# Cross-attention over heads, rebuilt as a software pipeline with the head sum on GpSimd and TensorE

### What is the reference?

```python
q = proj_split(Q, W_Q)
k = proj_split(K, W_K)
v = proj_split(V, W_V)
scores = jnp.einsum('bhqd,bhkd->bhqk', q, k) / jnp.sqrt(jnp.float32(dh))
attn = jax.nn.softmax(scores, axis=1)
ctx = jnp.einsum('bhqk,bhkd->bhqd', attn, v)
ctx = ctx.transpose(0, 2, 1, 3).reshape(b, s, d)
return jnp.einsum('bsd,ed->bse', ctx, W_O)
...
x = _layernorm(x + _L1_xattn_ref(x, ctx_1024, ctx_1024, ...), axis=-1)
```

### What was edited?

Each engine's program becomes one loop over pairs n. In step n VectorE shifts the scores of pair n and takes the reciprocal of pair n-1; ScalarE takes the exponential of pair n; GpSimd adds heads 0 to 3 to heads 4 to 7 of pair n and weighs pair n-1; TensorE makes the scores of pair n+1, the values of pair n-2, and at the end of the step sums the four remaining heads of pair n in PSUM by four products with the identity. The reciprocal reads PSUM. The exponentials have three buffers instead of two, the value tile two instead of one; `ps_o` holds values in its first half and the head sum in its second, and is copied out pair by pair. In even steps TensorE also projects the next group, and VectorE normalizes the group that it added x to in the odd step before. The group's input is loaded ahead of the weights.

```diff
-        v_wide = m.sb("v_wide", [T, G, XH, D])
-        e = m.sb("e", [T, PAIRS, XH, N2])
-        total_e = m.sb("total_e", [T, PAIRS, N2])
+        v_wide = m.sb("v_wide", [T, 2, G, XH, D])
+        e = m.sb("e", [T, E_SLOTS, XH, N2])          # E_SLOTS = 3
+        half_e = m.sb("half_e", [T, 2, XH // 2, N2])
-        ps_o = m.ps("ps_o", [T, BANK])
+        ps_o = m.ps("ps_o", [T, 2, N2])
...
         # tensor
+            def sum_heads(n):
+                pe.wait_ge(half_ready, n + 1)
+                if n > 0:
+                    pe.wait_ge(inv_ready, n)
+                if n >= 2:
+                    pe.wait_ge(att_ready, n - 1)
+                for j in range(XH // 2):
+                    last = nc.tensor.matmul(ps_o[:, 1, :], c.ident[:], half_e[:, n % 2, j, :], start=(j == 0), stop=(j == XH // 2 - 1), skip_group_check=True)
+                last.then_inc(sum_ready, 1)
+
+            def values(n):
+                i, pair = n // PAIRS, n % PAIRS
+                if pair == 0:
+                    pe.wait_ge(v_taken, i + 1)
+                pe.wait_ge(att_w_ready, n + 1)
+                if n > 0:
+                    pe.wait_ge(att_ready, n)
+                pe.wait_ge(inv_ready, min(n + 2, NP))
...
+            for n in range(FIRST, LAST + 1):
+                i, even = n // PAIRS, n % PAIRS == 0
+                if pair_at(n + 1):
+                    scores(n + 1)
+                if even and group_at(i - 2):
+                    output(i - 2)
+                if pair_at(n - 2):
+                    values(n - 2)
+                if even and group_at(i + 1):
...
+                    project(i + 1)
+                if not even:
+                    if group_at(i + 1):
+                        values_in(i + 1)
+                    if group_at(i + 2):
+                        turn_in(i + 2)
+                if pair_at(n):
+                    sum_heads(n)
...
         # scalar
+            for n in range(FIRST, LAST + 1):
+                i, even = n // PAIRS, n % PAIRS == 0
+                if pair_at(n):
+                    exp(n)
+                if pair_at(n - 2):
+                    copy_attention(n - 2)
+                if even and group_at(i + 1):
+                    for o, dst in enumerate((qT[:, 0, :], qT[:, 1, :], kT[:, 0, :], kT[:, 1, :])):
+                        copy_out((i + 1) * PER + 2 + o, dst)
...
         # gpsimd
+            def add_half(n):
+                pool.wait_ge(exp_ready, n + 1)
+                if n >= 2:
+                    pool.wait_ge(sum_ready, n - 1)
+                nc.gpsimd.tensor_tensor(half_e[:, n % 2, :, :], e[:, n % E_SLOTS, 0:XH // 2, :], e[:, n % E_SLOTS, XH // 2:XH, :], ALU.add).then_inc(half_ready, 1)
+
+            def weigh(n):
+                pool.wait_ge(inv_ready, n + 1)
+                nc.gpsimd.tensor_tensor(e[:, n % E_SLOTS, :, :], e[:, n % E_SLOTS, :, :], repeat(inv[:, n % 2, :], XH), ALU.mult).then_inc(att_w_ready, 1)
+
+            for n in range(FIRST, LAST + 1):
+                i, even = n // PAIRS, n % PAIRS == 0
+                if pair_at(n):
+                    add_half(n)
+                if pair_at(n - 1):
+                    weigh(n - 1)
+                if not even and group_at(i - 2):
+                    after.root(nc, pool, c, i - 2)
...
         # vector
-                    steps.then(nc.vector.tensor_reduce(total_e[:, pair, :], e[:, pair, :, :].rearrange("p h n -> p n h"), AX_X, ALU.add))
-                    steps.settle()
-                    nc.vector.reciprocal(inv[:, pair, :], total_e[:, pair, :]).then_inc(inv_ready, 1)
+            def invert(n):
+                dve.wait_ge(sum_ready, n + 1)
+                if n >= 2:
+                    dve.wait_ge(att_w_ready, n - 1)
+                nc.vector.reciprocal(inv[:, n % 2, :], ps_o[:, 1, :]).then_inc(inv_ready, 1)
...
+            for n in range(FIRST, LAST + 1):
+                i, even = n // PAIRS, n % PAIRS == 0
+                if pair_at(n):
+                    shift(n)
+                if pair_at(n - 1):
+                    invert(n - 1)
+                if even and group_at(i - 3):
+                    after.apply(nc, dve, total[:], lambda b: x_all[:, (i - 3) * G + b:(i - 3) * G + b + 1, :], i - 3, x_ready)
+                if not even and group_at(i - 2):
+                    add_x(i - 2)
```

More of the change, by code:

```diff
@@ L2404, in cross_attention @@
     PAIRS = G // 2
+    NP = NG * PAIRS
     N2 = 2 * T
+    E_SLOTS = 3
     with ExitStack() as stack:
@@ L2418, in cross_attention @@
         kT = m.sb("kT", [T, XK, GT])
-        v_wide = m.sb("v_wide", [T, G, XH, D])
-        e = m.sb("e", [T, PAIRS, XH, N2])
-        top = m.sb("top", [T, PAIRS, N2])
-        total_e = m.sb("total_e", [T, PAIRS, N2])
-        inv = m.sb("inv", [T, PAIRS, N2])
-        attT = m.sb("attT", [D, GT])
+        v_wide = m.sb("v_wide", [T, 2, G, XH, D])
+        e = m.sb("e", [T, E_SLOTS, XH, N2])
+        half_e = m.sb("half_e", [T, 2, XH // 2, N2])
+        top = m.sb("top", [T, 2, N2])
+        inv = m.sb("inv", [T, 2, N2])
+        attT = m.sb("attT", [D, PAIRS, N2])
         total = m.sb("total", [T, G, D])
@@ L2441, in cross_attention @@
         exp_ready = m.sem("exp_ready")
+        half_ready = m.sem("half_ready")
+        sum_ready = m.sem("sum_ready")
         inv_ready = m.sem("inv_ready")
@@ L2457, in cross_attention, with fill @@
         ALL_TAKEN = 2
+        FIRST, LAST = -3, NP + 2 * PAIRS
+        pair_at = lambda n: 0 <= n < NP
+        group_at = lambda i: 0 <= i < NG
         @block.sync
         def _(sp):
+            for dst, src in ((xg, x_all), (ctx, ctx_dram)):
+                sp.dma_start(dst[:], src[:, 0:G, :]).then_inc(group_in, 16)
             for dst, src in LOADS:
                 sp.dma_start(dst, src).then_inc(loaded, 16)
-            for dst, src in ((xg, x_all), (ctx, ctx_dram)):
-                sp.dma_start(dst[:], src[:, 0:G, :]).then_inc(group_in, 16)
-            def next_group(i):
+            for i in range(1, NG):
+                sp.wait_ge(filled, (i - 1) * PER + 2)
                 for dst, src in ((xg, x_all), (ctx, ctx_dram)):
[L2469 to L2475, removed]
+                    sp.dma_start(dst[:], src[:, i * G:(i + 1) * G, :]).then_inc(group_in, 16)
         @block.tensor
         def _(pe):
-            pe.wait_ge(loaded, ALL_LOADED)
-            pe.wait_ge(padded, 3)
-            def fill(seq, bank, emit):
+            def fill(seq, emit):
                 pe.wait_ge(taken, seq + 1)
-                emit(ps_t[:, bank, :]).then_inc(filled, 1)
+                emit(ps_t[:, seq % 2, :]).then_inc(filled, 1)
             def turn(src):
@@ L2491, in turn, with turn_in, project, values_in @@
                 return emit
[L2493 to L2501, removed]
+            def turn_in(i):
+                pe.wait_ge(group_in, i * 32 + 32)
+                fill(i * PER, turn(xg))
+                fill(i * PER + 1, turn(ctx))
+            def project(i):
+                pe.wait_ge(taken, i * PER + 2 + ALL_TAKEN)
                 for o, (w, src) in enumerate(((w_q, xT), (w_q, xT), (w_k, ctxT), (w_k, ctxT))):
                     k = o % 2
-                    fill(seq + 2 + o, (bank + o) % 2, lambda dst: nc.tensor.matmul(dst, w[:, k * XD:k * XD + T], src[:], start=True, stop=True))
-            def values_in():
+                    fill(i * PER + 2 + o, lambda dst: nc.tensor.matmul(dst, w[:, k * XD:k * XD + T], src[:], start=True, stop=True))
+            def values_in(i):
+                if i >= 3:
+                    pe.wait_ge(total_ready, i - 2)
+                pe.wait_ge(taken, i * PER + 2 + ALL_TAKEN)
                 for b in range(G):
@@ L2510, in values_in, with scores @@
                 last.then_inc(v_filled, 1)
[L2512 to L2516, removed]
+            def scores(n):
+                i, pair = n // PAIRS, n % PAIRS
+                if pair == 0:
+                    pe.wait_ge(taken, (i + 1) * PER + ALL_TAKEN)
+                if n > 0:
+                    pe.wait_ge(shifted, n)
+                for b in range(2):
+                    t = slice((pair * 2 + b) * T, (pair * 2 + b + 1) * T)
                     for k in range(XK):
@@ L2519, in scores @@
                             r = slice(j * QUAD, j * QUAD + XD)
-                            last = nc.tensor.matmul(ps_s[:, j, k, n * T:(n + 1) * T], kT[r, k, t], qT[r, k, t],
-                                                    start=(n == 0 and k == 0), stop=(n == 1 and k == XK - 1), skip_group_check=True)
+                            last = nc.tensor.matmul(ps_s[:, j, k, b * T:(b + 1) * T], kT[r, k, t], qT[r, k, t],
+                                                    start=(b == 0 and k == 0), stop=(b == 1 and k == XK - 1), skip_group_check=True)
                 last.then_inc(scores_ready, 1)
[L2524 to L2527, removed]
+            def sum_heads(n):
[8 more added lines that the diff above has]
+            def values(n):
```

(89 more changed lines are left out.)

### Where does the old version spend its time?

One profiled execution on the slowest core, in us unless ns is written; L12 is line 12 of the kernel. 1 busy time (PEld: TensorE's weight loads), 2 busy tenths in 40 slices (PEclk: granted clock), 3 DMA queues, 4 the chain that ended last, 5 costly groups with the idle time before them and its releaser, 6 DMA issues. The chain is left out here.

```text
span 2879.3 us, 48880 instructions
## 1 busy us (share of the span) xinstructions
PE 2162.3 (75%) x19339; PEld 1334.6 (46%) x19339; DVE 1974.9 (69%) x3225; ACT 1383.5 (48%) x2007; POOL 1329.9 (46%) x1015
## 2 busy tenths in 40 slices
PE   3889666776367699999689999999899975553703
PEld 1455444555145566666345554554445543342303
DVE  4565455887455456666358988888988884887576
ACT  1444315554155533333176666666666642221497
POOL 3432244555333100000059889898898892332001
PEclk7899877787578899999789999999999997665856
DMA  4331010000243110000122222222222221000001
GB/s 104 78 89 47 10 32 18 18 16 5 69 99 82 37 55 1 1 1 1 43 67 78 78 76 78 72 85 80 69 78 75 75 67 33 15 15 9 0 0 30
DMA packets 137521, 135.76 MB, mean 47 GB/s; under 512 B 22720, under 2 KB 131024, under 8 KB 134096
## 3 DMA queue, kind: packets, MB, share of 16 engines
q1 hardware_dynamic: 129744, 131.07, 15.8%
q10 hardware_dynamic: 7552, 1.58, 0.3%
HBM read 109.73 MB, written 16.58 MB: 44 GB/s over the span
## 5 line engine op out<-in xcount | busy, mean ns | idle before, releaser
L2293 POOL TENSOR_TENSOR mam_h<-mam_h,mam_c_all 128x1024 f32<-128x1024 f32 x256 | 658.0, 2585 | 91.2 <-DVE mam_h L2365 91.2
L2365 DVE TENSOR_TENSOR_SCAN mam_h<-mam_decay,mam_ps_b 128x1024 f32<-128x1024 f32 x256 | 574.9, 2275 | 101.0 <-PE mam_ps_b L1996 95.3
L1996 PEld LDWEIGHTS mam_ps_b<-mam_diag,mam_duT 64*128 64x128 f32 x4096 | 255.1, 193 | 217.4 <-DVE mam_h L2365 127.0
L2187 ACT ACTIVATE mam_decay<-mam_delta,mam_a_neg 128x508 f32<-128x508 f32 x512 | 331.4, 710 | 32.8 <-DVE mam_h L2365 28.6
L1996 PE MATMUL mam_ps_b<-mam_diag,mam_duT 64*128 64x128 f32 x4096 | 301.1, 290 | 53.8 <-DVE mam_h L2365 42.0
L760 DVE TENSOR_REDUCE at_top<-at_ps_s 128x8 f32<-128x1024 f32 x128 | 156.8, 1225 | 197.8 <-PE at_ps_s L485 196.5
L2015 PE MATMUL mam_ps_y<-mam_h,all_ident 64*64 64x512 f32 x2048 | 255.1, 614 | 13.6 <-POOL mam_h L2293 13.6
L1513 ACT ACTIVATE moe_silu<-moe_ps_g 128x512 f32<-128x512 f32 x144 | 85.9, 597 | 227.3 <-PE moe_ps_g L1456 205.2
L624 ACT ACTIVATE at_e<-at_ps_e 128x1024 f32<-128x1024 f32 x128 | 131.2, 1025 | 116.4 <-PE at_ps_e L485 112.2
L2269 POOL TENSOR_TENSOR mam_diag<-mam_halves,mam_b_col 128x512 f32<-128x512 f32 x128 | 137.6, 1075 | 41.3 <-ACT mam_b_col L2161 41.3
L1468 PEld LDWEIGHTS moe_ps_d<-moe_w_down,moe_hidden 128*128 128x128 f32 x1152 | 139.8, 192 | 33.9 <-issue 33.9
(11 more groups left out here) (357 smaller groups left out, 4503.3 us busy)
## 6 DMA issues: line engine op xcount, KB each, us to landing
mam_c_all<-mam_c_rows SPq DMA_DIRECT2D x256, 256.0 KB, 3.4
at_rows<-at_split SPq DMA_DIRECT2D x64, 192.0 KB, 2.9
at_q<-at_rows SPq DMA_DIRECT2D x32, 192.0 KB
at_k<-at_rows SPq DMA_DIRECT2D x32, 192.0 KB
at_q<-at_rows SPq DMA_DIRECT2D x32, 128.0 KB
at_k<-at_rows SPq DMA_DIRECT2D x32, 128.0 KB
all_x_all<-in_x SPq DMA_DIRECT2D x8, 256.0 KB, 4.8
at_q<-at_rows SPq DMA_DIRECT2D x32, 64.0 KB
```

Source lines behind the costliest of these rows:

```text
L1996: last = nc.tensor.matmul(ps_b[:, slot, odd, :, at // 2, x:x + HT], duT[r, d, s % DT, at, :], diag[r, chunk % SLOTS, at, :, :], start=True ...
L2187: last = nc.scalar.activation(decay[:, s % SLOTS, :, n, :, 1:T], src, ACT.Exp, scale=a_neg[:, d, s % DT, st:st + 1])
L2293: nc.gpsimd.tensor_tensor(flat(h[:, slot, :, :, :, :]), flat(h[:, slot, :, :, :, :]), flat(c_all[:, chunk, :, :, :, :]), ALU.mult).then_in ...
L2365: nc.vector.tensor_tensor_scan(row(h[:, s % H_SLOTS, :, :, :, :]), row(decay[:, s % SLOTS, :, :, :, :]), row(ps_b[:, s % 2, :, :, :, :]), ...
```

### How long did it take before?

| | |
|---|---|
| median of three runs | 2877.28 us |
| the profiled execution's own time | 2881.1 us |
| its span in the trace | 2879.3 us |
| mean granted TensorE clock | 0.86 |
| share of the span busy: PE, DVE, ACT, POOL | 75%, 69%, 48%, 46% |
| first instruction of the stage, last normalization of it | 2393.05 us, 2656.22 us |

### Faster or slower?

The edit saved 2.4% of the run time.

The changed kernel takes 2812.43 us (median of four runs, 2807.0 to 2814.58) against 2880.48 for the kernel before in its four runs: ratio 0.9761, 95% interval 0.9743 to 0.9779, 68 us less. The forecast was 2813 us.

A forecast was written before the change was run, and what follows sets the result against it. VectorE was taken to bound the cross-attention stage: 30.80 us a group less 11.3 plus 1.5 gave 21.0. Seven intervals saved 69 us, a later drain cost about 5, net -64: 2813 us, range 2795 to 2836.

The forecast's parts named there:

- Removed per group: 11.3 us, all on the path: VectorE, cross-attention: two head sums of 3.67 us and two waits of 1.98 leave each group, 11.3 us, leaving 19.5.
- GpSimd's cost: GpSimd, cross-attention: a half addition of 2.3 to 2.6 us beside the 4.51 us product, 15 us a group, below VectorE.
- Identity products 1.2 to 1.9 us, from a projection of 3.78 us for four of 512 columns: TensorE, head sum: four products of 256 columns a pair add 1.2 to 1.9 us, priced by the projection.
- 1.5 us a group for held operations and waits for scores: VectorE: small operations stretched by busy GpSimd and returning waits for scores add 1.5 us a group, giving 21.0.
- seven equal intervals of 21.0 us: Cross-attention stage: seven group intervals each save 9.8 us, 69 us in all.
- The 5 us of the forecast: End of the stage: the longer pipeline drains about 5 us later, by half addition, identity products and wider last-pair spacing.
- In series a group would take 43 us: Cross-attention: in-order queues defeat overlap, 19 us a pair, 43 a group, kernel 2960 us; slower by over 0.3%: chance 0.04.

### Why was the prediction right, and where two errors cancelled?

**The main cause.** The kernel is 68 us faster (ratio 0.9761) because VectorE set the pace of the cross-attention stage, and the change takes from it both the head sum (3.67 us a pair) and the waits, so that a group of four batches takes 22.4 us in place of 30.8. It needs both halves of the change. With the new order but the head sum back on VectorE the kernel took 2862.16 us (ratio 0.9933) and a group 29.6; with the head sum moved but the reciprocal in the same step as its shift (and TensorE's head sum ahead of the projection) it took 2907.99 us (ratio 1.0086) and a group 32.3 to 34.5. Singly they bring -16 and +29 us, together -68. The second of these figures has the order of TensorE in it, which by itself cost the changed kernel about 10 us (2822.74); if it cost as much there, which no run shows, the moved head sum without the step in between still brings no gain.

**"Removed per group: 11.3 us, all on the path": right.** The changed kernel's VectorE is busy 22.11 of 22.39 us, with neither a head sum nor a wait for an exponential. Putting the head sum back costs 29.6 - 22.4 = 7.2 us a group, near its two durations of 3.67; the small operations beside GpSimd changed as well, the normalizations by 2.1 us less and the variance by 1.9 more. GpSimd's cost held: the half addition took 2.35 us (2.3 to 2.6 forecast), and its busy time a group was 14.65 us (15 forecast).

**"Identity products 1.2 to 1.9 us, from a projection of 3.78 us for four of 512 columns": right by luck.** A product of this kind has two records in the trace (the four identity products are drawn as x8), so that row, x4, is two products and not four. Its columns are as many as those of the four identity products, and by it they cost 3.78 us. They took 1.89 us because TensorE stood at a granted clock of 1.00 there (its level of 2.4 GHz), where the row of the kernel before was read at 0.50 (1.2 GHz): the price of a product was read too low by a factor of two, and the clock made up for it. With the reciprocal back in the step of its shift the clock was at 0.50 and they did take 3.78 us.

**"1.5 us a group for held operations and waits for scores": the term that was mis-sized.** A steady group came to 22.4 us and not 21.0. Waits for scores did not come back in it. The hold did, and larger: the four normalizations stood 7.36 us in place of 1.11, while the variance fell from 2.60 to 0.73 and the wait of 1.12 for the root went away; 6.25 - 1.87 - 1.12 = +3.3 us, against the forecast's 1.5. From the 19.5 us that the removal leaves to 22.4 it is 2.9; the difference lies in overlaps of neighbouring operations. The trace of the kernel before had the evidence in its 2.60 us variance beside GpSimd's product; what I didn't do was lay the four normalizations against both of GpSimd's instructions, 2.36 and 4.53 us, whose back-to-back turns held the third operation and then the fourth.

That it is GpSimd that holds them is shown: in a form of the same instruction that also writes out a sum, the four took 1.30 us beside the same half addition, and in the form of the change they took 1.12 us where another order let them miss GpSimd. The variance's addition in the form with the sum took 0.16 us in the midst of GpSimd's product. The Trainium skill, SBUF — State Buffer, section Who interferes with whom, has a rule for this: tensor_scalar can take the port pair that VectorE shares with GpSimd, except in the form that also writes out its accumulator, and whichever engine issues first has the pair for its whole instruction while the other blocks. The runs agree, with 7.36 against 1.30 us.

**What the hold costs in time.** Not what one reads off the row. With the normalizations alone freed, by 6 us a group, the kernel took 2811.9 us, no less than the changed kernel's 2812.43: the time came back as 3.83 us at the variance, still held, and as waits for values and head sum. With the variance freed too the kernel took 2790.55 us (ratio 0.9685 against 0.9761), a group 17.3 to 18.8 us. So both holds together cost about 22 us of the changed kernel; the times of that run spread over 18.6 us, so the figure is rough.

**The steady group too long, the first groups too short: they cancelled.** I took seven equal intervals of 21.0 us and a saving of 9.8 each, 69 us. Measured from the start of the first group's work on VectorE to that of the last group's, the seven intervals went from 210.1 to 139.0 us, 71.0 less. In the changed kernel the first three took 13.0, 14.7 and 21.2 us, since normalization starts later in the longer pipeline, and saved 12.3, 16.1 and 9.6; the last four took 22.4 to 22.9 and saved 7.9 to 8.4 each. From there to the end of the last normalization it took 42.6 us in place of 37.9, 4.6 more. The 5 us of the forecast were put on the half addition, the identity products and a wider spacing; what stands in that stretch is four groups' normalizations in place of two, two of them held (7.34 and 5.26 us), so that the agreement is luck. The first work on VectorE began 16.2 us after the stage before in place of 17.3: 71.0 - 4.6 + 1.2 = 67.6, of 68 measured. The forecast was a saving of 64 us from 2877.28; that its 2813 us met 2812.43 so closely is also because the kernel before, measured again, took 2880.48.

**"In series a group would take 43 us": the danger was real, its size too high.** The run with the reciprocal in the same step as its shift is that case in part, since weighting and values still overlapped. VectorE waited 8.24 us a pair between shift and reciprocal, where the kernel before waited 1.98 and then summed for 3.67. It was slower than the kernel before, with VectorE busy 15.39 us of 32.46.

**What is left, and left open.** Without any hold a group of 17.64 us is 15.59 us of VectorE's work, 1.40 of waiting for the head sum, 0.52 of a wait for its own statistics, and gaps; in the group of 18.84 the wait for the head sum is 2.97. TensorE has its other work of the step ahead of that sum, and where its granted clock fell (scores, output and values at 0.69 in place of 1.00) the wait was the longer one. Moving the sum ahead of the projection is not the way out: there TensorE waits for GpSimd (2.05 us), VectorE waits for the scores, and the kernel took 2818.97 us without holds and 2822.74 with them. A place for the head sum between these two was not tried, so whether the wait can be saved stays open.

### What carries over to other kernels?

Moving work from the engine that sets the pace to others pays only if the longer way round is hidden by a step of the pipeline; here either half alone brought -0.7% or +0.9%, and both -2.4%. Before an idle GpSimd is filled, lay its new instructions against every small operation of VectorE that the trace has once shown stretched beside GpSimd, and count a hold for each instruction that they can meet. A hold is drawn as busy time, and taking one away tells little until the next one in the loop is gone too. Before a row is used as a price, compare its count with the program's (two records a product here) and read its granted clock.

### What did the runs show of the hardware?

- Four VectorE normalizations of 128x128, 0.34 us each and 1.11 together where GpSimd was idle, stood 7.36 us beside a GpSimd addition of 2.36 and a product of 4.53: the third and the fourth were held, one by each, at 2.46 and 4.57 us. The same four in the form with an extra sum ended in 1.30 us. The variance's addition, on only 128x4, took 0.17 us where GpSimd was idle and 2.60 to 3.84 beside its product.
- The same four identity products took 3.78 us at a granted clock of 0.50 (1.2 GHz) and 1.89 at 1.00 (2.4 GHz). In the changed kernel the scores behind a wait of 4.84 us took 2.10 us at 0.50, those behind a wait of 0.97 us 1.17 at 1.00: there the long wait was paid twice, as idle time and as slower products behind it. Over a group the clock was 0.66 in 32.46 us, 0.88 in the changed kernel's 22.39, and 1.00 in groups of 17.3 and 17.6 us, but also in one of 19.25 us with waits of 1.87 and 2.05 us for the half addition.
